# Perceiver block with routed experts: fifteen fill-in matmuls in the router, a reordered first expert tile, split low parts, and a finish on four engines

### What does this kernel compute?

```python
x = x + xattn(layernorm(x), ctx, Wq, Wkv)          # softmax attention over 257 keys
x = x + retention(layernorm(x), Wq, Wk, Wv)        # S[None] * Q, S scanned over time, summed over the batch
def ffn(x):                                        # x: (128, 32, 256)
    pooled = x.mean(axis=1)                        # the router
    h = jnp.tanh(pooled @ W1 + b1)
    probs = jax.nn.softmax(h @ W2 + b2, axis=-1)   # 8 zones
    top_p, top_i = jax.lax.top_k(probs, 3)
    w = einsum('bk,bke->be', top_p / top_p.sum(-1, keepdims=True), one_hot(top_i, 8))
    zone_outputs = 0
    for e in range(8):
        z = gelu(x @ Wa[e]) @ Wb[e]                # 256 -> 1024 -> 256
        zone_outputs += z * w[:, e, None, None]
    return x + zone_outputs
x = x + ffn(layernorm(x))
```

### What was edited?

The router's TensorE program issues seven plain fp32 matmuls of 128 columns after the position counts and eight after the plan, into a PSUM bank whose content nothing reads. In the first tile (S) TensorE multiplies the slot weights after three up-projection chunks, where it did so in tile 1 before; ScalarE makes the high part of the inputs after three GELUs and copies the slot weights after the fourth. Of the four low weight parts GpSimd now takes 0, 1 and 3, and VectorE takes part 2 in two halves, at the last two chunks of a tile; ScalarE makes the first high weight part one chunk earlier and the inputs' high part one chunk later. In the finish every fourth half-step goes through ScalarE (copy from PSUM to `cols`) and GpSimd (add) in place of VectorE.

```diff
--- before.py
+++ after.py
@@ -731,6 +731,11 @@
         for dc in range(DC):
             sp.dma_start(m.acc[:, dc, PAD:], xnT[:, dc, PAD:]).then_inc(m.acc_seeded, 16)
 
+    def stay_warm(pe, n):
+
+        for _ in range(n):
+            pe.matmul(psum[3][:, 0:P], m.ones[:, :], m.ident[:, :], start=True, stop=True)
+
     def on_pe(pe):
         pe.wait_ge(m.decayed, 2)
         for dc in range(DC):
@@ -785,6 +790,7 @@
         pe.wait_ge(picked_ready, 1)
         pe.matmul(psPos, before[:, :], picked[:, :], start=True, stop=True)
         pe.matmul(psCnt, m.ones[:, :], picked[:, :], start=True, stop=True).then_inc(pos_done, 1)
+        stay_warm(pe, 7)
         pe.wait_ge(job_ready, 1)
         pe.wait_ge(first_ready, 1)
         for k in range(TOP):
@@ -795,6 +801,7 @@
             pe.wait_ge(hot_ready, k + 1)
             last = pe.matmul(psCol, job_s[:, k, :], hot[k][:, :], start=(k == 0), stop=(k == TOP - 1))
         last.then_inc(col_done, 1)
+        stay_warm(pe, 8)
 
     def slot_weights(pe):
 
@@ -1012,7 +1019,7 @@
     cols_ready, cols_rest, own_ready, x_hi, x_lo, added, up_done, gelu_done, h_lo, down_done = (
         sem("e_" + n) for n in ("cols_ready", "cols_rest", "own_ready", "x_hi", "x_lo", "added", "up_done", "gelu_done",
                                 "h_lo", "down_done"))
-    m.added = added
+    m.added, m.cols = added, cols
 
     size = lambda t: SIZE[ORDER[t]]
     is_wide = lambda t: ORDER[t] != "S"
@@ -1038,12 +1045,15 @@
         q = w % 2
         copy(part_of(k, wa_s[q][0], wb_s[q][0]), part_of(k, raw_a, raw_b)).then_inc(w_hi[k], 1)
 
-    def lo_part(eng, w, k):
+    def lo_part(eng, w, k, half=None):
 
         eng.wait_ge(w_hi[k], w + 1)
         q = w % 2
-        eng.tensor_tensor(part_of(k, wa_s[q][1], wb_s[q][1]), part_of(k, raw_a, raw_b),
-                          part_of(k, wa_s[q][0], wb_s[q][0]).bitcast(F32), ALU.subtract).then_inc(w_lo[k], 1)
+        cut = lambda t: t if half is None else t[:, half * t.shape[1] // 2:(half + 1) * t.shape[1] // 2, :]
+        last = eng.tensor_tensor(cut(part_of(k, wa_s[q][1], wb_s[q][1])), cut(part_of(k, raw_a, raw_b)),
+                                 cut(part_of(k, wa_s[q][0], wb_s[q][0])).bitcast(F32), ALU.subtract)
+        if half != 0:
+            last.then_inc(w_lo[k], 1)
 
     def plan_of(eng, t):
 
@@ -1116,7 +1126,7 @@
         for w, t in enumerate(WIDE):
             if w + 1 < len(WIDE):
                 set_free(pool, w + 1)
-                for k in PARTS[0:3]:
+                for k in (0, 1, 3):
                     lo_part(pool, w + 1, k)
             if t + 1 < TILES and not is_wide(t + 1):
                 gather_own(t + 1)
@@ -1154,12 +1164,14 @@
             act.activation(h_s[fc % 4][0][:, 0:n], hidden, ACT.Gelu_apprx_tanh).then_inc(gelu_done, 1)
             act.activation(hidden, hidden, ACT.Gelu_apprx_tanh).then_inc(gelu_done, 1)
 
-        high_x(0)
         for fc in range(FC):
             gelu_own(0, fc)
+            if fc == 2:
+                high_x(0)
+            if fc == 3:
+                route.parts["copy_weights"](act)
             if fc >= 4:
                 high_w(0, PARTS[fc - 4])
-        route.parts["copy_weights"](act)
         for t in range(1, TILES):
             if not is_wide(t):
                 for fc in range(FC):
@@ -1168,10 +1180,10 @@
             w = wide_of(t) + 1
             for fc in range(FC):
                 gelu_wide(t, fc)
-                if w < len(WIDE) and fc == 2:
+                if w < len(WIDE) and fc == 3:
                     high_x(w)
-                if w < len(WIDE) and 3 <= fc < 7:
-                    high_w(w, PARTS[fc - 3])
+                if w < len(WIDE) and fc in (2, 4, 5, 6):
+                    high_w(w, PARTS[(2, 4, 5, 6).index(fc)])
 
     def on_dve(dve):
         DVE = mybir.EngineType.DVE
@@ -1223,8 +1235,8 @@
                     combine(t - 1, v, fc - 2)
                 if fc == 4 and w < len(WIDE):
                     low_x(w)
-                if fc == 7 and w < len(WIDE):
-                    lo_part(dve, w, PARTS[3])
+                if fc >= 6 and w < len(WIDE):
+                    lo_part(dve, w, 2, fc - 6)
 
     def on_pe(pe):
         def bank_free(t, fc):
@@ -1300,8 +1312,8 @@
                 if t > 0 and fc == 1 and other:
                     down(t - 1, FC - 2)
                     down(t - 1, FC - 1)
-                    if t == 1:
-                        route.parts["slot_weights"](pe)
+                if t == 0 and fc == 2:
+                    route.parts["slot_weights"](pe)
                 if fc >= 2:
                     down(t, fc - 2)
         for fc in (FC - 2, FC - 1):
@@ -1316,39 +1328,56 @@
     G, BUF = 4, 4
     STEPS = NG // G
     X3_STORES = 8
-    turned, summed = (sem("f_" + n) for n in ("turned", "summed"))
-    x3_of = lambda i: m.x3_back_rows[:, i * G * D:(i + 1) * G * D]
-
-    def on_pool(pool):
-        pass
-
-    def on_act(act):
-        pass
+    turned, summed, copied, summed_too = (sem("f_" + n) for n in ("turned", "summed", "copied", "summed_too"))
+    x3_of = lambda k: m.x3_back_rows[:, k * 2 * D:(k + 1) * 2 * D]
+    bank = lambda k: psum[k % (2 * BUF)][:, :]
+    BY_TWO = [k for k in range(2 * STEPS) if k % 4 == 2]
+    by_two = lambda k: sum(u < k for u in BY_TWO)
+    held = lambda n: m.cols[:, n % 2, :]
+
+    def freed(pe, k):
+
+        if k >= 0:
+            if k in BY_TWO:
+                pe.wait_ge(copied, by_two(k + 1))
+            else:
+                pe.wait_ge(summed, k + 1 - by_two(k + 1))
 
     def on_pe(pe):
         pe.wait_ge(m.added, PIECES * TILES)
-        for i in range(STEPS):
-            for h in range(2):
-                wait_for(pe, summed, 2 * (i - BUF) + h + 1)
-                for g in range(2):
-                    for dc in range(DC):
-                        o, c = g * D + dc * P, PAD + (i * G + 2 * h + g) * P
-                        last = turn(pe, psum[2 * (i % BUF) + h][:, o:o + P], m.acc[:, dc, c:c + P], m.ident[:, :])
-                last.then_inc(turned, 1)
+        for k in range(2 * STEPS):
+            freed(pe, k - 2 * BUF)
+            for g in range(2):
+                for dc in range(DC):
+                    o, c = g * D + dc * P, PAD + (2 * k + g) * P
+                    last = turn(pe, bank(k)[:, o:o + P], m.acc[:, dc, c:c + P], m.ident[:, :])
+            last.then_inc(turned, 1)
 
     def on_dve(dve):
-        for i in range(STEPS):
-            if i % 2 == 0:
-                dve.wait_ge(m.x3_back[i // 2], 16)
-            for h in range(2):
-                dve.wait_ge(turned, 2 * i + h + 1)
-                x3 = x3_of(i)[:, 2 * h * D:2 * (h + 1) * D]
-                dve.tensor_tensor(x3, psum[2 * (i % BUF) + h][:, :], x3, ALU.add).then_inc(summed, 1)
+        for k in range(2 * STEPS):
+            if k not in BY_TWO:
+                dve.wait_ge(m.x3_back[k // 4], 16)
+                dve.wait_ge(turned, k + 1)
+                dve.tensor_tensor(x3_of(k), bank(k), x3_of(k), ALU.add).then_inc(summed, 1)
+
+    def on_act(act):
+        for n, k in enumerate(BY_TWO):
+            act.wait_ge(turned, k + 1)
+            wait_for(act, summed_too, n - 1)
+            act.activation(held(n), bank(k), ACT.Copy).then_inc(copied, 1)
+
+    def on_pool(pool):
+        for n, k in enumerate(BY_TWO):
+            pool.wait_ge(m.x3_back[k // 4], 16)
+            pool.wait_ge(copied, n + 1)
+            pool.tensor_tensor(x3_of(k), held(n), x3_of(k), ALU.add).then_inc(summed_too, 1)
 
     def on_sp(sp):
         for i in range(STEPS):
-            sp.wait_ge(summed, 2 * i + 2)
-            sp.dma_start(out_v[:, i * G:(i + 1) * G, :], x3_of(i).rearrange("p (g d) -> p g d", d=D)) \
+            sp.wait_ge(summed, 2 * i + 2 - by_two(2 * i + 2))
+            wait_for(sp, summed_too, by_two(2 * i + 2))
+            sp.dma_start(out_v[:, i * G:(i + 1) * G, :],
+                         m.x3_back_rows[:, i * G * D:(i + 1) * G * D].rearrange("p (g d) -> p g d", d=D)) \
                 .then_inc(m.x3_stored, 16)
         sp.wait_ge(m.x3_stored, 16 * (X3_STORES + STEPS))
```

### Where does the old version spend its time?

The page is one execution under the profiler, slowest core; times in us unless marked ns, Lnnn a source line. Parts: engine busy times, 40 slices in busy tenths (PEclk is TensorE's granted clock), DMA queues, the critical chain, the costliest instruction groups (busy, mean ns, idle before and its releaser), DMA issues.

```text
span 941.1 us, 20456 instructions
## 1 busy us (share of the span) xinstructions
PE 872.7 (93%) x5882; PEld 732.2 (78%) x5882; DVE 531.3 (56%) x1367; ACT 537.6 (57%) x1063; POOL 398.6 (42%) x710
## 2 busy tenths in 40 slices
PE   6799999999973589999999999999999999999995
PEld 4577778777842378888888888888888888899995
DVE  2466666666649734536354545444466655677755
ACT  4365656666624646465656556464666666677750
POOL 3122222222217345454543535252555554578840
PEclk9999999999985779999999999999999999999999
DMA  8844454444203196252534243432223333355595
GB/s 286 266 153 151 151 152 153 149 158 162 83 1 134 57 394 221 91 179 91 171 99 146 102 135 112 136 107 74 89 90 107 100 109 102 124 179 162 160 296 192
DMA packets 97977, 137.01 MB, mean 146 GB/s; under 512 B 4066, under 2 KB 62562, under 8 KB 97634
## 3 DMA queue, kind: packets, MB, share of 16 engines
q1 hardware_dynamic: 97890, 136.00, 44.5%
HBM read 123.41 MB, written 8.39 MB: 140 GB/s over the span
## 4 chain that ended last, share of the span: by engine, by line
PE 63%; DVE 4%; issue 2%; ACT 0%; DVEq 0%; ACTq 0%
PE pair L1283 28%; PE pair L1256 27%; PE pair L1290 3%; PE pair L1265 3%; DVE x_rows L1346 1%; DVE bn L861 1%; DVE ret_q L852 1%; PE pair L83 1%; PE pair L749 0%; DVE pool_w L873 0%; DVEq L1056 0%; PE pair L741 0%; ACT ret_q L812 0%; DVE bn L865 0%; DVE x_all L856 0%
## 5 line engine op out<-in xcount | busy, mean ns | idle before, releaser
L1219 DVE TENSOR_TENSOR h_lo<-pair,h_hi 128x512 fp32r<-128x512 f32 (+1 forms) x224 | 132.2, 601 | 230.3 <-ACT pair L1155 226.4
L1045 POOL TENSOR_TENSOR wa_lo<-raw_a,wa_hi 128x1024 fp32r<-128x1024 f32 x54 | 136.9, 2535 | 211.1 <-ACT wa_hi L1127 211.1
L1154 ACT ACTIVATE h_hi<-pair 128x512 fp32r<-128x512 f32 (+1 forms) x224 | 118.6, 529 | 165.4 <-PE pair L1256 164.5
L1283 PE MATMUL pair<-h_hi,wb_hi 128*128 128x512 f32 (+1 forms) x448 | 160.4, 358 | 8.7 <-issue 8.7
L1256 PE MATMUL pair<-x_hi,wa_hi 128*128 128x512 f32 (+1 forms) x448 | 160.2, 357 | 0.0
L1256 PE MATMUL pair<-x_lo,wa_hi 128*128 128x512 f32 (+1 forms) x448 | 159.1, 355 | 0.0
L1283 PE MATMUL pair<-h_lo,wb_hi 128*128 128x512 f32 (+1 forms) x448 | 159.1, 355 | 0.0
L1256 PE MATMUL pair<-x_hi,wa_lo 128*128 128x512 f32 (+1 forms) x448 | 159.0, 355 | 0.0
L1283 PE MATMUL pair<-h_hi,wb_lo 128*128 128x512 f32 (+1 forms) x448 | 159.0, 355 | 0.0
L1155 ACT ACTIVATE pair<-pair 128x512 f32<-128x512 f32 (+1 forms) x224 | 118.0, 527 | 0.0
L1183 DVE SCALAR_TENSOR_TENSOR acc<-pair,slot_w,acc 128x64 f32 x408 | 90.6, 275 | 33.9 <-PE pair L1290 27.2
(11 more groups left out here) (203 smaller groups left out, 1388.6 us busy)
## 6 DMA issues: line engine op xcount, KB each, us to landing
acc<-in_ctx_dram SPq DMA_DIRECT2D x32, 1024.0 KB
raw_a<-in_L_ffn_Wa_dram SPq DMA_DIRECT2D x56, 512.0 KB, 3.6
raw_b<-in_L_ffn_Wb_dram SPq DMA_DIRECT2D x56, 512.0 KB, 3.9
own_a<-in_L_ffn_Wa_dram SPq DMA_DIRECT2D x16, 512.0 KB, 5.7
own_b<-in_L_ffn_Wb_dram SPq DMA_DIRECT2D x16, 512.0 KB, 6.6
x_all<-in_x_dram SPq DMA_DIRECT2D x8, 512.0 KB, 7.0
xnT<-in_ctx_dram SPq DMA_DIRECT2D x32, 128.0 KB
out_dram<-x_all SPq DMA_DIRECT2D x8, 512.0 KB, 3.0
```

Of the source, the lines that this page charges most:

```text
L1045: eng.tensor_tensor(part_of(k, wa_s[q][1], wb_s[q][1]), part_of(k, raw_a, raw_b), part_of(k, wa_s[q][0], wb_s[q][0]).bitcast(F32), ALU.sub ...
L1154: act.activation(h_s[fc % 4][0][:, 0:n], hidden, ACT.Gelu_apprx_tanh).then_inc(gelu_done, 1)
L1219: dve.tensor_tensor(lo, psH[fc % 4][:, 0:size(t) * T], hi.bitcast(F32), ALU.subtract).then_inc(h_lo, 1)
L1283: last = pe.matmul(psZ[r][dc][:, 0:n], wb_s[q][a][:, fc, dc * P:(dc + 1) * P], h_s[fc % 4][b][:, 0:n], start=(fc == 0 and k == 0), stop=(f ...
```

### How fast was the old version?

| what | before |
|---|---|
| time, median of 3 | 944.15 us |
| the profiled execution | 943.0 us, span 941.1 us |
| mean granted TensorE clock | 0.97 |
| TensorE matmul busy | 872.7 us, 93% |
| VectorE, ScalarE, GpSimd busy | 531.3, 537.6, 398.6 us |
| DMA | 137.01 MB, 146 GB/s on average |

### What was predicted before the run?

From the second tile on TensorE bounds the kernel, leaving its waits to win; DMA sets the end. Start 3.5, mid tiles 6 and finish 0 to 0.5 us gave 944.15 - 9.5 = 934.6 us, range 931.3 to 938.6.

### Did it help?

New time over old: 1.0243, so slower.

The changed kernel takes 966.51 us (median of 5 runs, 966.16 to 968.51) against 944.15 us: a ratio of 1.0243, interval 1.0222 to 1.0263. It is slower by 22.4 us, where 9.5 us less was forecast. The profiled execution's span is 964.3 us against 941.1 us.

A forecast was written before the change was run, and what follows sets the result against it.

The forecast's parts named there:

- the start: Router, first tile and tile 1: TensorE waits and half clock worth 5.5 us in sum, of which 3.5 us counted as gained.
- the mid tiles: Eight TensorE stops of 0.83 to 0.85 us closed by an earlier h_lo: 8 x 0.75 = 6 us gained.
- the finish: Stores at the end: DMA sets the end, so freeing VectorE gives only 0 to 0.5 us.
- The prediction's strongest argument for a slower kernel: ScalarE waits in tile 1 until about 355; GpSimd delays mid-tile gathers 1 us each: about 947 us; slower chance 0.02.
- two halves of VectorE's subtraction: Mid tiles: the 3.34 us subtraction splits into halves of about 1.67 us, starting the next h_lo about 0.8 us earlier.
- The prediction's deduction of 2 us: Start: 5.5 us cut to 3.5 because acc's seed lands only at 351.92 and the first high weight part's load queues behind.
- the 0.97 us stop in tile 1: Tile 1: TensorE stops because ScalarE holds the GELU behind the slot weights' copy; counted as 1.0 us of the 5.5.

### Why was the prediction wrong?

The main cause: the change made GpSimd's third subtraction wait for the last high part of the weights, and the gather of the next S tile's columns stood behind it in GpSimd's order of work. TensorE waited 1.88 us for that gather before each of six S tiles, and in four places then ran twelve matmuls at the lower clock, 4.31 us in place of 2.74. Putting the gather ahead of that subtraction, and nothing else, brought 966.51 us to 945.41 us. The new distribution of the weight parts alone, put into the kernel before, made 966.64 us out of 943.71 us.

The two profiled spans differ by 23.2 us. Of these, 1.5 us arose before TensorE was ready for the first of the six S tiles, 19.0 us from there to the first matmul of the sixth, 2.9 us from there to the finish, and the finish itself was 0.2 us shorter.

Point by point:

- **S tiles: left out of the sum.** The forecast of 9.5 us less was a sum of three terms: the start 3.5 us, the mid tiles 6 us, the finish 0 to 0.5 us. The S tiles among the B tiles had none. GpSimd's move from parts 0, 2, 1 to 0, 1, 3 got no term, though its third input now comes one chunk (2.72 us among the B tiles) later. In the trace of before, TensorE began an S tile at 437.08 and the gather's copies ended at 436.35, so the slack was 0.7 us: 2.7 us later leaves about 2 us of waiting, which is what came. The prediction's strongest argument for a slower kernel did see GpSimd behind the last high part, but put the delay at the gathers of the mid tiles and the time at about 947 us. The delay stood at the steps from a B tile to an S tile, and four of the six stops were followed by the lower clock as well.
- **Mid tiles: forecast 6 us gained, measured about 2 us more waiting.** The step that failed is that two halves of VectorE's subtraction take 1.67 us each because the whole took 3.34 us. The whole was long because it stood beside one subtraction of GpSimd; beside none it took 1.22 us. Each half met one of GpSimd's own and ended 0.56 and 0.54 us behind it: 2.12 and 2.55 us, 4.67 us together. Waits for hidden values in these tiles were 7.7 us before and 9.9 us after. With GpSimd's subtractions for these tiles cut to 32 columns, and the gather first, the halves took 0.68 us each, and the waits 1.7 us. The Trainium skill, SBUF — State Buffer, section "Who interferes with whom", says that a VectorE instruction with two SBUF inputs contends with a GpSimd instruction that reads SBUF, and that the one issued second blocks until the first is finished. The ends measured here, 0.56 and 0.54 us behind those of GpSimd's subtractions, agree.
- **Start: forecast 3.5 us gained, nothing reached the end.** The wait of 1.50 us for the first GELU went, and the first tile reached full clock early (1.00 from 335 to 340 us, 0.58 before). Tile 1 then began at 339.98 in place of 342.13. But it ran into data that came no sooner: ScalarE waited 7.19 us for a weight load that was issued 1.8 us earlier than before (340.01 against 341.83) and landed 1.4 us later (354.6 against 353.2), and TensorE stopped 2.77 us. With the old distribution of the weight parts put back into the changed kernel, ScalarE waited 7.47 us for GpSimd's gather instead, TensorE stopped 3.02 us, and the kernel took 943.85 us, no faster than before. The prediction's deduction of 2 us for such waits was too small. It also counted the 0.97 us stop in tile 1 as gained by moving the copy of the slot weights. In the kernel before, the first GELU of tile 1 did stand behind that copy (347.60 behind 347.19). In the changed kernel it stood behind the rounding of tile 1's own last weight part (344.33 behind 343.37), for which ScalarE had waited for a load, and the stop was again 0.97 us.
- **Finish: right.** From the first turning matmul to the end it took 16.5 us before (924.62 to 941.1) and 16.3 us after (947.98 to 964.3). The stores moved 341 GB/s in the last full stretch of 5 us in either kernel; VectorE's four fewer sums did not shorten it beyond that.

Not settled: the fill-in matmuls were not run by themselves, so what they alone give to the whole kernel stays open. The first three up-projection chunks stand ahead of the slot weights in TensorE's order, so that these chunks ran faster (1.58 us in place of 2.90) does not come from the earlier slot weights.

### What carries over to other kernels?

When work is redistributed over engines that take it in order, look behind each moved item: an operation that now waits for a later input holds everything queued after it, also what feeds another engine in another kind of tile. A long operation beside a busy partner should not be assumed to halve when it is cut; find out first whether it computes or is blocked, since each piece can be blocked again. And an earlier start gains only as far as the next data that arrives at its old time.

### What did the runs show of the hardware?

A stop of TensorE of 1.88 us was followed by the lower clock in four of six places, where twelve matmuls took 4.31 to 4.34 us in place of 2.74, and by none in the first and the sixth (2.77 and 2.75 us), where the stop was the same. So a stop of one length did and did not bring the clock down.

In the first tile the first three up-projection chunks (x12 in the timeline) took 2.90 us in both kernels without the fill-in matmuls. In four kernels that have them and issue the same TensorE program up to there they took 1.58, 1.58, 1.87 and 2.47 us: when the clock rises differs from run to run.
